# Dense and sorted halves in a mixture-of-experts layer: 1024 of 2048 tokens go only through their two chosen experts

**Profiler page.** How to read it: one execution, slowest core, us unless ns; L and a number is a source line. 1 busy time by engine, 2 the same in 40 slices (tenths; PEclk the granted TensorE clock), 3 DMA queues, 4 the chain that set the end, 5 groups by cost and what they waited for, 6 DMA issues and landing times. The chain is left out here.

```text
span 1484.2 us, 23516 instructions
## 1 busy us (share of the span) xinstructions
PE 1418.5 (96%) x8781; PEld 662.3 (45%) x8781; DVE 1192.8 (80%) x2192; ACT 1046.7 (71%) x1202; POOL 1056.3 (71%) x514
## 2 busy tenths in 40 slices
PE   6899999999999999999999999999999499899997
PEld 3433444444444444444444444444444266565664
DVE  6788888888888888888888888888878778756464
ACT  5777777777777877777777777777767455556564
POOL 2966989888898989897988989897510034455554
PEclk9999999999999999999999999999999789999999
DMA  1000001000000001000001000002021000000000
GB/s 41 1 15 21 17 15 15 15 16 19 18 16 15 15 15 22 15 16 15 15 15 22 15 15 15 16 18 76 15 64 57 1 1 1 2 9 7 0 7 8
DMA packets 25186, 25.98 MB, mean 18 GB/s; under 512 B 12536, under 2 KB 13312, under 8 KB 25088
## 3 DMA queue, kind: packets, MB, share of 16 engines
q1 hardware_dynamic: 25088, 24.68, 7.2%
HBM read 23.50 MB, written 1.17 MB: 17 GB/s over the span
## 5 line engine op out<-in xcount | busy, mean ns | idle before, releaser
L766 DVE TENSOR_TENSOR probs<-score_pv_ps,shift 128x512 f32<-128x512 f32 x1024 | 665.1, 686 | 157.9 <-PE score_pv_ps L613 157.8
L721 ACT ACTIVATE probs<-probs,cb_all 128x1024 f32<-128x1024 f32 x512 | 587.7, 1148 | 176.8 <-DVE probs L766 173.6
L611 PE MATMUL score_pv_ps<-q_hi,kc_hi 128*128 128x512 f16 x1024 | 389.5, 380 | 1.7 <-DVE probs L766 0.9
L612 PE MATMUL score_pv_ps<-q_lo,kc_hi 128*128 128x512 f16 x1024 | 388.1, 379 | 0.0
L613 PE MATMUL score_pv_ps<-q_hi,kc_lo 128*128 128x512 f16 x1024 | 388.1, 379 | 0.0
L684 ACT ACTIVATE dif_abs<-max_ps 128x1024 f32<-128x1024 f32 x248 | 252.0, 1016 | 89.7 <-PE max_ps L569 86.8
L749 DVE CUSTOM_DVE_ANT_0 dif_abs<-max_ps,dif_abs 128x1024 f32<-128x1024 f32 x248 | 301.3, 1215 | 0.3 <-ACT dif_abs L684 0.3
L886 POOL TENSOR_TENSOR a_lo<-a,a_hi 128x512 f16<-128x512 f32 x128 | 148.0, 1163 | 124.6 <-ACT a_hi L949 117.5
L506 POOL TENSOR_TENSOR wdT_lo<-probs,wdT_hi 128x2048 f16<-128x2048 f32 x44 | 180.5, 4102 | 3.7
L611 PEld LDWEIGHTS score_pv_ps<-q_hi,kc_hi 128*128 128x128 f16 x1024 | 99.6, 97 | 180.9 <-DVE probs L766 56.1
L506 POOL TENSOR_TENSOR wuT_lo<-probs,wuT_hi 128x2048 f16<-128x2048 f32 x43 | 176.4, 4102 | 3.6
(11 more groups left out here) (204 smaller groups left out, 1721.4 us busy)
## 6 DMA issues: line engine op xcount, KB each, us to landing
shift<-shift_rows SPq DMA_DIRECT2D x60, 256.0 KB, 3.6
kc_scratch<-L_ffn_W_down SPq DMA_DIRECT2D x2, 1024.0 KB, 5.0
x<-L_attn_query SPq DMA_DIRECT2D x4, 256.0 KB, 3.8
out<-x SPq DMA_DIRECT2D x4, 256.0 KB, 2.4
shift_rows<-negmax SPq DMA_DIRECT2D x60, 2.0 KB, 1.4
taps_all<-L_attn_conv_w SPq DMA_DIRECT2D x8, 3.0 KB, 2.3
w_raw<-L_attn_Wq SPq DMA_DIRECT2D x1, 64.0 KB
w_raw<-L_attn_Wk SPq DMA_DIRECT2D x1, 64.0 KB
```

Source lines behind the costliest of these rows:

```text
L611: nc.tensor.matmul(dst, kc_hi[:, h % 3, ks], q_hi[:, qs], start=True, stop=False)
L612: nc.tensor.matmul(dst, kc_hi[:, h % 3, ks], q_lo[:, qs], start=False, stop=False)
L721: nc.scalar.activation(two, two, ACT.Exp, bias=cb_all[:, 0, h:h + 1], scale=1.0 / SQD).then_inc(exp_done, 1)
L766: nc.vector.tensor_tensor(probs[:, (h * NT + kt) % PRING, c, :], score_bank(h, s), shift[:, par, c, :], ALU.add).then_inc(sub_done, 1)
```

**Timings so far.**

| what | value |
| --- | --- |
| time, median of 3 runs | 1486.1 us (1485.75 to 1486.59) |
| the profiled execution: its time, its span | 1485.96 us, 1484.2 us |
| mean granted TensorE clock, as a share of full speed | 0.987 |
| busy share of the span | TensorE 96%, VectorE 80%, ScalarE 71%, GpSimd 71% |
| busy in the 50 us from 1350 on | TensorE 48.2, VectorE 28.2, ScalarE 29.7, GpSimd 27.7 us, clock 1.00 |
| from issue to landing, 256 KB | store of `out` 2.4 us, loads of `shift` 3.6 us |

**Computes.**

```python
x = L0_attn_query                                          # (1, 2048, 128)
x = x + _layernorm(_L0_attn_ref(_layernorm(x, axis=-1), ...), axis=-1)
x = x + _layernorm(_L0_ffn_ref(_layernorm(x, axis=-1), ...), axis=-1)

def _L0_ffn_ref(x, gate_W, W_gate, W_up, W_down):          # 8 experts, F = 512, D = 128
    xf = x.reshape(B * T, D)
    logits = xf @ gate_W.T
    pi = _sinkhorn(-logits)                                # 20 iterations
    _, top_idx = jax.lax.top_k(pi, 2)
    g = jnp.einsum('nd,efd->enf', xf, W_gate)
    u = jnp.einsum('nd,efd->enf', xf, W_up)
    y = jnp.einsum('enf,edf->end', jax.nn.silu(g) * u, W_down)
    n_ar = jnp.arange(xf.shape[0])
    out = jnp.zeros_like(xf)
    for k in range(2):
        out = out + y[top_idx[:, k], n_ar] * pi[:, k:k + 1]
    return out.reshape(B, T, D)
```

**Modification.** Tokens are split by index within the partition. The first two groups of 512 stay in dense passes 0 and 1. The other 1024 tokens, each with two choices, make 2048 rows. In pass 1, TensorE and VectorE compute the place of each row in an order sorted by expert, with each expert's rows padded to a multiple of 128; this makes at most 23 tiles. GpSimd scatters the normalised rows to DRAM in 16 indirect DMAs, and SyncE loads them back by tile. Each of the 23 tiles is transposed, split in two fp16 halves and taken through the expert that its register names; the low half of the hidden values is now made by VectorE, and GpSimd scatters each tile's output to its token's place in DRAM. SyncE loads the pairs, and VectorE weighs, normalises and adds them for the last two groups. The loops over passes are gone, and the dense functions are as before.

```diff
+DENSE = 2
+ST = NT - DENSE * TPC
+NSLOT = (2 * ST * P + NX * (P - 1)) // P
...
+SCATTER_AT = {5 + i * 5 // 3: i for i in range(2 * ST)}
+ROWS_AT = (8, 12)
...
-            for c in range(NC):
+            slot_rows = sorted_rows.rearrange("(s p) r -> p s r", p=P)
+            def store(c):
                 ts = slice(c * TPC, (c + 1) * TPC)
                 sp.wait_ge(y_ready, c + 1)
                 sp.dma_start(tokens[:, ts, :], x[:, ts, :]).then_inc(out_in, 16)
+            sp.wait_ge(fill_ready, 2)
+            sp.dma_start(slot_rows, fill[:, None, :].broadcast_to([P, NSLOT, ROW])).then_inc(filled, 16)
+            for c in range(DENSE - 1):
+                store(c)
+            sp.wait_ge(scattered, 16 * 2 * ST)
+            for i, group in enumerate(GROUPS):
+                sp.dma_start(xs[:, group.start:group.stop, :], slot_rows[:, group.start:group.stop, :]).then_inc(xs_in[i], 16)
+            store(DENSE - 1)
+            sp.wait_ge(ys_out, 16 * NSLOT)
+            for c in range(DENSE, NC):
+                ts = slice((c - DENSE) * TPC, (c - DENSE + 1) * TPC)
+                sp.dma_start(yt[:, ts, :, :], token_rows.rearrange("(p t k) d -> p t k d", t=ST, k=2)[:, ts, :, :]).then_inc(yt_in[c - DENSE], 16)
+            for c in range(DENSE, NC):
+                store(c)
             sp.wait_ge(out_in, 16 * NC)
...
+            def scatter_tokens(i):
+                t, k = divmod(i, 2)
+                if i == 0:
+                    pool.wait_ge(filled, 16)
+                    pool.wait_ge(rows_ready, 2)
+                    pool.wait_ge(tables_ready, 6)
+                    pool.wait_ge(place_ready, 1)
+                nc.gpsimd.indirect_dma_start(sorted_rows, bass.IndirectOffsetOnAxis(place_i[:, k, t:t + 1], 0),
+                                             rows[:, k, t, :], None).then_inc(scattered, 16)
...
+            def scatter_outputs(n):
+                if n == 0:
+                    pool.wait_ge(xs_to_ready, 1)
+                pool.wait_ge(ys_ready, n + 1)
+                nc.gpsimd.indirect_dma_start(token_rows, bass.IndirectOffsetOnAxis(xs_to[:, n:n + 1], 0),
+                                             ys[:, n, :], None, bounds_check=2 * ST * P - 1, oob_is_err=False).then_inc(ys_out, 16)
...
-            with pool.Fori(1, NC) as c:
+                if n == 0:
+                    tables()
+            for c in range(1, DENSE):
                 for n in range(HID):
                     hidden_lo(c, n, False)
+                    if c == DENSE - 1 and n in SCATTER_AT:
+                        scatter_tokens(SCATTER_AT[n])
+            for n in range(NSLOT):
+                scatter_outputs(n)
...
+            def slot_columns(i):
+                group = GROUPS[i]
+                act.wait_ge(xT_done, i + 1)
+                nc.scalar.activation(xT_hi[:, group.start * P:group.stop * P], bank[5][:, 0:len(group) * P], ACT.Copy).then_inc(xT_hi_ready, 1)
+            def slot_silu(n):
+                act.wait_ge(gu_done, DENSE * HID + n + 1)
+                nc.scalar.activation(sg[:, n % 3, :], slot_banks(n)[0][:, :], ACT.Silu, scale=1.0 / WSCALE).then_inc(sg_ready, 1)
+            def slot_hi(n):
+                act.wait_ge(y_done, DENSE * NX + n - 7 if n >= 8 else DENSE * NX - 1 + n // 4)
+                act.wait_ge(a32_ready, DENSE * HID + n + 1)
+                nc.scalar.activation(slot_hidden(a_hi, n), a32[:, n % ARING, :], ACT.Copy).then_inc(a_hi_ready, 1)
+            def slot_output(n):
+                act.wait_ge(y_done, DENSE * NX + n + 1)
+                nc.scalar.activation(ys[:, n, :], slot_y(n), ACT.Copy).then_inc(ys_ready, 1)
+            slot_columns(0)
+            for n in range(NSLOT):
+                if n % TPC == 1 and n // TPC + 1 < len(GROUPS):
+                    slot_columns(n // TPC + 1)
+                if n >= 2:
+                    slot_output(n - 2)
+                slot_silu(n)
+                if n:
+                    slot_hi(n - 1)
+                if n == 4:
+                    norm_guess(DENSE - 1)
+            slot_hi(NSLOT - 1)
+            for n in range(NSLOT - 2, NSLOT):
+                slot_output(n)
...
+            def positions():
+                dve.wait_ge(tables_ready, 6)
+                dve.wait_ge(position_done, 1)
+                link(nc.vector.tensor_reduce(counts[:, :], position_ps[:, ST * NX:2 * ST * NX].rearrange("p (t e) -> p e t", e=NX), axis=AX.X, op=ALU.add))
+                link(nc.vector.tensor_tensor(grid[:, :, :], counts[:, :, None].broadcast_to([P, NX, NX]),
+                                             thresholds[:, None, :].broadcast_to([P, NX, NX]), ALU.is_gt))
+                link(nc.vector.tensor_reduce(tiles[:, :], grid[:, :, :], axis=AX.X, op=ALU.add))
+                link(nc.vector.tensor_tensor(grid[:, :, :], before[:, :, :], tiles[:, None, :].broadcast_to([P, NX, NX]), ALU.mult))
+                link(nc.vector.tensor_reduce(base[:, :], grid[:, :, :], axis=AX.X, op=ALU.add))
+                link(nc.vector.scalar_tensor_tensor(position[:, :, :], base[:, None, :].broadcast_to([P, ST, NX]), float(P),
+                                                    position_ps[:, 0:ST * NX].rearrange("p (t e) -> p t e", e=NX), ALU.mult, ALU.add))
+                for k in range(2):
+                    link(nc.vector.tensor_tensor(both[:, :, :], hots[:, k, NT - ST:NT, :], position[:, :, :], ALU.mult))
+                    link(nc.vector.tensor_reduce(place[:, k, :], both[:, :, :], axis=AX.X, op=ALU.add))
+                nc.vector.tensor_copy(place_i[:, :, :], place[:, :, :]).then_inc(place_ready, 1)
+                link(nc.vector.tensor_tensor(slot_grid[:, :, :], slots[:, :, None].broadcast_to([P, NSLOT, NX]),
+                                             base[:, None, :].broadcast_to([P, NSLOT, NX]), ALU.is_ge))
+                link(nc.vector.tensor_reduce(slot_expert[:, :], slot_grid[:, :, 1:NX], axis=AX.X, op=ALU.add))
+                nc.vector.tensor_scalar(slot_weights[:, :], slot_expert[:, :], float(FT), None, ALU.mult).then_inc(slot_weights_ready, 1)
...
+            def slot_low_columns(i):
+                group = GROUPS[i]
+                cols = slice(group.start * P, group.stop * P)
+                dve.wait_ge(xT_hi_ready, i + 1)
+                nc.vector.tensor_tensor(xT_lo[:, cols], bank[5][:, 0:len(group) * P], xT_hi[:, cols], ALU.subtract).then_inc(xT_ready, 1)
+            def slot_product(n):
+                dve.wait_ge(a_lo_ready, DENSE * HID + n - ARING + 1)
+                dve.wait_ge(sg_ready, DENSE * HID + n + 1)
+                nc.vector.scalar_tensor_tensor(a32[:, n % ARING, :], sg[:, n % 3, :], 1.0 / WSCALE, slot_banks(n)[1][:, :],
+                                               ALU.mult, ALU.mult).then_inc(a32_ready, 1)
+            def slot_lo(n):
+                dve.wait_ge(a_hi_ready, DENSE * HID + n + 1)
+                nc.vector.tensor_tensor(slot_hidden(a_lo, n), a32[:, n % ARING, :], slot_hidden(a_hi, n), ALU.subtract).then_inc(a_lo_ready, 1)
+            def weigh_pairs(c):
+                dve.wait_ge(yt_in[c - DENSE], 16)
+                dve.wait_ge(y_ready, c)
+                for t in range(TPC):
+                    g = (c - DENSE) * TPC + t
+                    dst = mix[:, (NX - 1) % 2, t, :]
+                    nc.vector.tensor_scalar(dst, yt[:, g, 0, :], pair_weight[:, g, 0:1], None, ALU.mult).then_inc(pair_step, 1)
+                    dve.wait_ge(pair_step, g + 1)
+                    last = nc.vector.scalar_tensor_tensor(dst, yt[:, g, 1, :], pair_weight[:, g, 1:2], dst, ALU.mult, ALU.add)
+                last.then_inc(weigh_done, NX)
+            weigh(DENSE - 1, NX - 2, False)
+            weigh(DENSE - 1, NX - 1, False)
+            slot_low_columns(0)
+            for n in range(NSLOT):
+                if n == 0:
+                    for i in range(len(GROUPS)):
+                        dve.wait_ge(xs_in[i], 16)
+                    nc.vector.tensor_copy(xs_to[:, :], xs[:, :, E]).then_inc(xs_to_ready, 1)
+                if n % TPC == 1 and n // TPC + 1 < len(GROUPS):
+                    slot_low_columns(n // TPC + 1)
+                slot_product(n)
+                if n:
+                    slot_lo(n - 1)
+                if n == 2:
+                    output_statistics(DENSE - 1)
+                if n == 6:
+                    normalise(DENSE - 1)
+            slot_lo(NSLOT - 1)
+            for c in range(DENSE, NC):
+                weigh_pairs(c)
+                output_statistics(c)
+                normalise(c)
...
+            def token_positions():
+                cols = lambda a, b: slice(a * NX, b * NX)
+                pe.wait_ge(tables_ready, 6)
+                pe.wait_ge(both_ready, 1)
+                pe.wait_ge(a32_ready, (DENSE - 1) * HID + POS_AT - 1)
+                ranks, totals = position_ps[:, 0:ST * NX], position_ps[:, ST * NX:2 * ST * NX]
+                nc.tensor.matmul(ranks, tri[:, :], both[:, :, :], start=True, stop=False)
```

(153 more changed lines are left out.)

8 lines of the change are left out of this document (2 added, 6 removed).

**After the run.** Slower: a run takes 3.1% more time than it did.

The changed kernel takes 1531.8 us (median of 4 runs, 1529.88 to 1534.39) against 1485.9 us before: a ratio of 1.0313, 95% interval 1.030 to 1.0325, so 46 us slower.

A forecast was written before the change was run, and what follows sets the result against it. TensorE sets the pace where the change acts, but the new tile loop is serial. Tiles 117, plus 4 + 5 + 7 + 17, minus 130 for two dense passes, gave +20 us: 1506 us, range 1474 to 1545.

The forecast's parts named there:

- the loop is serial: In the tile loop, TensorE can't start the next tile before the previous down product; one tile takes about 4.6 us.
- the allowance of 0.5 us a tile: Added to each tile's 4.6 us for a dip of TensorE's clock, a register load and register weight addresses.
- the term: All tiles of the new loop together: 23 x 5.1 = 117 us.
- About 4 us where TensorE waits for the positions: In the second dense pass, TensorE's wait for the row positions adds about 4 us.
- About 5 us for 16 scatters squeezed between GpSimd's subtractions: Scatters between GpSimd's subtractions, which take 1.16 us each and stand on the chain, add about 5 us.
- About 7 us from the last scatter: Before the tiles, the path through reload, transposes and splits to the first tile adds about 7 us.
- About 17 us: The end gains a scatter with landing (3.5), reload (about 4), weighing, and a second group's statistics and normalisation.
- The way to the other side: Free register load, clock up, overlapping handoffs: tiles 3.8 us, side costs 25, total -18, 1468 us; chance of faster 0.18.

**Why the prediction was right in direction and short in size.**

The prediction said slower, by 20 us; measured were 46. The main cause is the time of a tile: 6.3 us, of which 2.5 are a round trip through ScalarE and VectorE that TensorE waits for, and in the rest its matmuls are slowed by the low clock or held up by the register load and the register instructions. The 23 tiles took 144.9 us, 6.3 us each, in place of two passes of 130.1 us together, and the other costs were 29 us (10 before the end of the dense part, 3.5 at the entry, 15.6 at the end), so that a tile would have had to take (130.1 - 29.1) / 23 = 4.4 us for no change. The tile is that long for two reasons, each shown by a run: with the down product moved one more tile behind, and nothing else, the kernel took 1475.9 us in place of 1531.8, and with constant expert numbers in place of the register it took 1493.6. With both it took 1444.4, in a single run.

- That the loop is serial, and that each tile holds a round trip from the last up matmul through silu, product and low half to the first down matmul, was right. It was put at 2.58 us (0.4 + 0.60 + 0.69 + 0.69 + 0.2) and was 2.47 in the tile read. Hiding it, by the down product one more tile behind, took 56 us off, and brought the clock back from 0.68 to 1.00 in the stretch of the tiles.
- The step that failed is the allowance of 0.5 us a tile for the low clock and the register together. In one tile of the changed kernel's trace the 24 up matmuls took 2.42 us, the twelve down matmuls 0.86 and the gap beside them 0.71, together 3.99 us, where 2.0 + 0.5 had been put (the 2.0 is 36 matmuls at the 0.056 us of the kernel before; at the 0.06 that was named it would be 2.2). So clock and register cost 2.0 us in that tile and not 0.5. Over all tiles the term was 144.9 us for 117, 28 us more. The whole sum was short by 24 between the profiled executions (43.9 for 20), so the other terms together were 4 us too high. That they came so close is luck, as their errors run from 4.3 us too high to 3.8 too low and cancel.
- Inside that term: the register load stands alone in TensorE's queue before each up product. Moved into the wait, where it hides, it gave 14 us (1518.0 us). Filling the idle time with matmuls nobody needs gave 13 us (1518.9 us): it brought the clock to 1.00, but the up matmuls then started 0.081 us apart and not 0.056, as TensorE's queue also has two register instructions for every three of them, and 16 of these take 1.9 us. At the lower clock the matmuls start 0.107 us apart with them or without. So clock and address arithmetic overlap: mending one uncovers the other. Constants take away the load and the arithmetic, and give back part of the clock (0.88 for 0.68).
- With constants and the upper clock, the matmuls start 0.056 us apart, each with its own weight load. The Trainium skill, "TensorE: Matmul & The Clock Gate", section "Back-to-back issue gap", states the columns divided by 2.4 GHz plus 2.5 ns for an isolated gap, which is 0.056 us for 128, and about 0.081 us for a sustained stream of pairs of weight load and matmul. This trace agrees with the first figure also for a stream of such pairs; 0.079 to 0.081 us is seen here only beside the register instructions.
- "About 4 us where TensorE waits for the positions" was 7.3: the position matmuls (about 2 us), the wait for VectorE's chain of eleven small operations (2.9), and then two blocks at the low clock (twelve matmuls 0.43 us apart for 0.216, 2.6 us).
- "About 5 us for 16 scatters squeezed between GpSimd's subtractions" was 0.7 in the body of the pass. Each takes GpSimd 0.98 us, and at 1.16 us a subtraction both fit in the 7.9 us that an expert takes. But the last scatter stands ahead of the last low half, and of the 48 down matmuls after it 33 start 0.107 us apart and not 0.056; this end of the pass took 3.8 us more, of which these two make 1.0 and 1.7. The rest of the 3.8 isn't explained.
- "About 7 us from the last scatter" to the first tile was 9.2 (1349.5 to 1358.7), but only 3.5 of them stand behind the last down product, as the reload ran beside it. "About 17 us" more for the end was 15.6: 3.2 from the last down product to the landing of the last scatter, 3.6 for the reload, and 8.8 as two groups are weighed and normalised and not one.
- The way to the other side, a tile of 3.8 us with 25 us beside it, did not come: it needed a free register and a clock that stays up. In the order with the down product two behind, a tile took 3.63 us and the kernel did come out faster than before, by 0.7%.

Open is how the other 24 us of the constants divide between the arithmetic and the clock. Tiles at the upper clock took 5.14 us with the register instructions and 4.27 without, from which 19 us for the arithmetic and 5 for the clock are estimated; no run shows it.

**What to carry to other kernels.**

Saving TensorE work by cutting it in small pieces pays only if the pieces are laid out so that none waits for its own round trip; count the loop from one product to the same product of the next piece, not the engine's sum. Here the work of a tile was 2.0 us and its loop 6.3. Keep one more piece between a product and its consumer, load registers where the engine waits anyway, and price the instructions that build an address beside a short matmul.

**What the runs showed of the hardware.**

- A load of one number into TensorE's register cost 0.6 us of its time where it stood between two tiles, with nothing else moved (gap 0.71 us, then 0.11). The load itself takes 0.30 us in the trace; two more instructions of the same line, of 0.15 and 0.02 us, follow it.
- Matmuls of 128 columns with two register instructions to every three of them mostly start 0.077 to 0.087 us apart at the upper clock, and 0.056 with constant addresses; at the lower clock both show 0.107. In the second tile they start 0.057 us apart despite the register: there the register instructions began at 1361.3 and the matmuls at 1361.9, behind the transposes.
- Idle times of 2.2 us in each 6.5 went with a mean granted clock of 0.68 over 125 us. With nearly the same wait (2.1 us) in tiles of 4.5 us on average (constants) it was 0.88 over 85 us, with the wait filled or hidden 1.00.
- An indirect scatter of 128 rows took GpSimd 0.98 us, and landed 2.1 us after it began.
